# Attention kernel, batch next to the last: its two grams are completed by an exchange through DRAM instead of by TensorE transposes

**Profiler page.** How to read it: one execution, slowest core, us unless ns; L and a number is a source line. 1 busy time by engine, 2 the same in 40 slices (tenths; PEclk the granted TensorE clock), 3 DMA queues, 4 the chain that set the end, 5 groups by cost and what they waited for, 6 DMA issues and landing times.

```text
span 963.8 us, 13258 instructions
## 1 busy us (share of the span) xinstructions
PE 955.7 (99%) x4818; PEld 828.5 (86%) x4818; DVE 696.8 (72%) x1954; ACT 323.0 (34%) x632; POOL 146.0 (15%) x155
## 2 busy tenths in 40 slices
PE   9999999999999999999999999999999999999997
PEld 8888888988888888888988889888888988889886
DVE  4467868767785777858777786777868777685588
ACT  5333243232422423243232432424243232432341
POOL 2002120021200212111021200212111021200231
PEclk9999999999999999999999999999999999999999
DMA  8332363442534534353442535434353442533001
GB/s 220 87 66 74 102 146 105 110 160 80 122 110 115 148 99 115 115 119 122 121 144 81 137 100 123 148 95 116 108 137 115 120 137 89 137 99 120 1 23 66
DMA packets 216016, 106.78 MB, mean 111 GB/s; under 512 B 140560, under 2 KB 187920, under 8 KB 215952
## 3 DMA queue, kind: packets, MB, share of 16 engines
q1 hardware_dynamic: 189504, 91.91, 34.4%
q10 hardware_dynamic: 26448, 14.04, 5.0%
HBM read 63.44 MB, written 42.47 MB: 110 GB/s over the span
## 4 chain that ended last, share of the span: by engine, by line
PE 98%; DMA 1%; DVE 1%; issue 0%; ACT 0%; POOL 0%; POOLq 0%; ACTq 0%; DVEq 0%
PE ring L345 24%; PE ring L347 24%; PE ring L346 24%; PE g_bank L345 8%; PE g_bank L347 8%; PE g_bank L346 8%; PE g_bank L340 1%; DMA off_turned<-off 0%; PE ring L340 0%; PE ring L498 0%; PE g_bank L388 0%; DMA off<-off_turned 0%; PE g_bank L383 0%; PE ring L419 0%; PE ring L422 0%
## 5 line engine op out<-in xcount | busy, mean ns | idle before, releaser
L785 DVE TENSOR_TENSOR zg_lo<-ring,zg_hi 128x512 fp32r<-128x512 f32 x64 | 43.9, 689 | 102.1 <-ACT zg_hi L612 102.0
L1252 POOL TENSOR_TENSOR rstd<-var_eps,neg_half 128x1 f32<-128x1 f32 x64 | 41.2, 644 | 417.4 <-DVE var_eps L1012 415.2
L345 PE MATMUL ring<-xT_hi,wlT_hi 128*128 128x512 f32 x256 | 101.2, 395 | 0.0
L345 PE MATMUL ring<-xT_hi,wgT_hi 128*128 128x512 f32 x252 | 100.2, 397 | 0.0
L347 PE MATMUL ring<-xT_hi,wlT_lo 128*128 128x512 f32 x256 | 99.7, 389 | 0.0
L346 PE MATMUL ring<-xT_lo,wlT_hi 128*128 128x512 f32 x256 | 99.7, 389 | 0.0
L345 PE MATMUL ring<-wvo_hi,xT_hi 128*128 128x512 f32 x256 | 99.7, 389 | 0.0
L347 PE MATMUL ring<-wvo_hi,xT_lo 128*128 128x512 f32 x256 | 99.6, 389 | 0.0
L346 PE MATMUL ring<-wvo_lo,xT_hi 128*128 128x512 f32 x256 | 99.6, 389 | 0.0
L346 PE MATMUL ring<-xT_lo,wgT_hi 128*128 128x512 f32 x252 | 98.5, 391 | 0.0
L347 PE MATMUL ring<-xT_hi,wgT_lo 128*128 128x512 f32 x252 | 98.2, 390 | 0.0
(11 more groups left out here) (145 smaller groups left out, 2215.8 us busy)
## 6 DMA issues: line engine op xcount, KB each, us to landing
xb<-in_x_dram SPq DMA_DIRECT2D x60, 256.0 KB, 4.5
out_dram<-y SPq DMA_DIRECT2D x60, 256.0 KB, 2.0
k_turned<-ag SPq DMA_DIRECT2D x56, 256.0 KB, 2.5
y<-in_x_dram SPq DMA_DIRECT2D x14, 1024.0 KB, 7.1
off_turned<-off SPq DMA_DIRECT2D x28, 384.0 KB, 2.3
al<-k_turned SPq DMA_DIRECT2D x112, 64.0 KB, 2.2
al<-k_turned ACTq DMA_DIRECT2D x112, 64.0 KB, 2.7
off<-off_turned SPq DMA_DIRECT2D x56, 96.0 KB, 2.4
```

What stands on the lines that cost most here:

```text
L345: nc.tensor.matmul(psum, lh, rh, start=k == 0, stop=False)
L785: nc.vector.tensor_tensor(pair[1][:, i, :], bank[:, :], pair[0][:, i, :].bitcast(F32), ALU.subtract).then_inc(evacuated, 1)
L1252: nc.gpsimd.tensor_tensor(rstd[:, i:i + 1], var_eps[:, i:i + 1], neg_half[:, 0:1], ALU.pow)\
```

**Starting point.**

| what | value |
|---|---|
| median of 3 runs | 965.83 us (965.66 to 965.98) |
| profiled execution: time, span | 965.84 us, 963.8 us |
| PE, DVE, ACT, POOL busy | 955.7, 696.8, 323.0, 146.0 us |
| granted TensorE clock | 0.999 |
| chain that ended last, TensorE's share | 98% |
| `off_turned<-off` (store), median us to landing | 2.3 |
| `off<-off_turned` (fetch), median us to landing | 2.4 |
| `y<-in_x_dram` (1024 KB), median us to landing | 7.1 |

**Computes.**

```python
z_l = einsum('bnd,ed->bne', h, W_lang)
z_g = einsum('bnd,ed->bne', h, W_grav)
v   = einsum('bnd,ed->bne', h, W_V)
zn  = z_l / maximum(norm(z_l), EPS)
A_l = maximum(einsum('bnd,bmd->bnm', zn, zn), 0) * not_eye
d2  = maximum(sq + sq^T - 2 * einsum('bnd,bmd->bnm', z_g, z_g), 0)
A_g = exp(-d2 / (2 sigma^2)) * not_eye
K   = w_l * row_stochastic(A_l * mask) + (1 - w_l) * row_stochastic(A_g * mask)
out = einsum('bnm,bmd->bnd', K, v) @ W_O^T
x   = layernorm(x + out)
```

**Patch.** In `last_two` the batch next to the last stores, fetches and copies its two sets of mirror blocks as the loop does. The order of tiles, of ScalarE's steps and of VectorE's steps up to the scale of `al` becomes the loop's: those bodies are taken out of `batch` as `until_zl` and `until_scales`, and both callers use them. TensorE's `mirror` stays for the last batch, and K of both batches is still transposed by TensorE. The loads of the residual rows of the two last batches come behind the two exchanges in SyncE's queue.

```diff
-LAST = (BATCH[:5] + [BATCH[6], BATCH[5]] + BATCH[7:10]
+LAST = (BATCH[:10]
...
             def last_two(b, stream):          # sync
+                turn_off("g", b, gg_off)
+                turn_off("l", b, gl_off)
                 load_residual(b)
...
                 s.gram_g(0)                   # tensor
                 s.project("zg", 0)
-                s.mirror_g(0)
-                for i in range(1, T):
-                    s.project("zg", i)
+                s.hsq_as_rows(0)
+                s.project("zg", 1)
+                s.project("zg", 2)
                 s.gram_l(0)
-                s.project("zl", 0)
-                s.mirror_l(0)
+                s.project("zg", 3)
                 s.r_as_rows(0)
-                for i in range(1, T):
+                for i in range(T):
                     s.project("zl", i)
                 s.project("u", 0)
...
-                s.copy_off(0, gg_diag, gg_off)    # scalar
-                s.widen_hsq(0)
...
-                s.copy_off(0, gl_diag, gl_off)
...
+                until_zl(s)
                 s.hi("u", 1, 0, u[1])
...
-                    dve.wait_ge(gg_full, db + 1)
+                    dve.wait_ge(gg_full, 1)
...
-                        dve.wait_ge(gl_full, db + 1)
+                        dve.wait_ge(gl_full, 1)
...
-                s.diagonals(0, gg_rows, 0.5, hsq, gg_diag)   # vector
...
-                s.scale_of_al(0)
+                until_scales(s)
+                s.lo("zl", 1, 2, zl)
+                s.combine(0, 0)
+                s.lo("zl", 1, 3, zl)
                 s.lo("u", 1, 0, u[1])
-                for i in range(T):
+                for i in range(1, T):
                     s.combine(0, i)
```

More of the change, by code:

```diff
@@ L700, in scale_ag, with until_zl @@
                             .then_inc(ag_scaled, 1)
-            def batch(b, parity, stream):
-                s = Steps(b, stream)
+            def until_zl(s):
                 s.widen_hsq(0)
@@ L722, in batch @@
                     s.hi("zl", 1, i, zl)
+            def batch(b, parity, stream):
+                s = Steps(b, stream)
+                until_zl(s)
                 s.hi("u", 1, 0, u[1 - parity])
@@ L739, in last_two @@
                 s = Steps(b, stream)
-                s.copy_off(0, gg_diag, gg_off)
-                s.widen_hsq(0)
[L742 to L749, removed]
-                s.copy_off(0, gl_diag, gl_off)
[L751 to L756, removed]
+                until_zl(s)
                 s.hi("u", 1, 0, u[1])
@@ L1045, in normalise_half, with until_scales @@
                                             ALU.subtract, ALU.mult).then_inc(half_done, 1)
-            def batch(b, parity, stream):
-                s = Steps(b, stream)
-                u_next = u[1 - parity]
+            def until_scales(s):
                 s.diagonals(0, gg_rows, 0.5, hsq, gg_diag, turned=gg_off)
@@ L1075, in batch @@
                 s.scale_of_al(0)
+            def batch(b, parity, stream):
+                s = Steps(b, stream)
+                u_next = u[1 - parity]
+                until_scales(s)
                 s.combine(0, 0)
@@ L1120, in last_two @@
                 s = Steps(b, stream)
-                s.diagonals(0, gg_rows, 0.5, hsq, gg_diag)
-                s.lo("zg", 1, 0, zg)
-                s.exponents_row(0)
-                for i in range(T):
[L1125 to L1138, removed]
+                until_scales(s)
                 s.lo("zl", 1, 2, zl)
-                s.mask_al(0, 0)
-                s.mask_al(0, 1)
+                s.combine(0, 0)
                 s.lo("zl", 1, 3, zl)
-                s.mask_al(0, 2)
-                s.mask_al(0, 3)
-                s.scale_of_al(0)
                 s.lo("u", 1, 0, u[1])
-                for i in range(T):
+                for i in range(1, T):
                     s.combine(0, i)
```

**Forecast.** TensorE was taken to bound the kernel, with 98% of the chain that ended last. Removed transposes (1.31 us) and the removed pause (0.16 us) sum to 1.47 us, from 965.83 to 964.4 us, range 963.7 to 965.6.

**After the run.** The kernel needs nearly the same time, 0.15% less.

| | before | changed |
|---|---|---|
| median of 17 runs each | 965.91 us | 964.09 us |
| ratio to before, 95% interval | | 0.9985 [0.9979, 0.9991] |
| span of the profiled execution | 963.8 us | 962.2 us |

The kernel became 1.82 us faster by the medians; the interval of the ratio stands for 0.9 to 2.0 us. The two profiled executions differ by 1.6 us in span, and by 1.83 us in time (965.84 and 964.01 us). The 0.2 us between the two lie outside the span, and not by chance: time less span is 2.01 to 2.11 us in 21 executions of the kernel before and 1.81 to 1.94 us in the 17 of the changed kernel. What takes these 0.2 us is not shown.

A forecast was written before the change was run, and what follows sets the result against it.

The forecast's parts named there:

- What leaves TensorE: Changed batch: two groups of six mirror transposes leave TensorE's queue, 0.65 and 0.66 us of the chain, 1.31 us together.
- The pause before the last batch's first gram: TensorE's wait for the last masked `al` before that gram, 0.16 us, goes because the loop's order finishes the mask earlier.
- The sum: Transposes and pause together save 1.47 us of the kernel's time, giving 964.36 us.
- What the other engines take on costs nothing: Transposes and copies moved to VectorE and ScalarE fall where both have idle time, so add nothing by themselves.
- The shift reaches the end: Behind the changed batch, TensorE's products pace VectorE and GpSimd until the last batch's K, so the saving carries through.
- The exchange comes no later than in the loop: In the changed batch no load of x follows the exchange; in the loop it has about 0.5 us to spare.
- The way to slower: A 4.27 us store stalls TensorE 1.5 us, the second residual load adds 2 us: 967.9 us; slower by over 0.2%: 0.04.

**Why the prediction was right.**

Here the stage is the stretch from the first matmul of the changed batch's first gram to the first transpose of its K, and the exchange is the way of the mirror blocks through DRAM.

The main cause of the measured outcome is that TensorE lost twelve 128 x 128 transposes while it set the end: they account for 1.30 of the 1.55 us by which the stage became shorter (46.10 to 44.55 us). In the kernel before, the two groups of six took 0.65 and 0.66 us of the chain that ended last. With the new order kept and these transposes put back, the kernel took 966.10 us against 965.86 for the kernel before: no gain. With the exchange put into the old order it took 964.68 us: most of the gain. With 48 transposes added to the changed kernel it took 968.95 us, 4.86 more, where 48 times 0.109 us is 5.2. Another 0.2 us of the gain came from outside the profiled span; its cause stays open.

Point by point:

- **What leaves TensorE: 1.31 us.** Confirmed. From the first matmul of the next batch's `zg` to the first of its `u` in the stage the kernel before needs 30.47 us (874.33 to 904.80), the changed one 29.17 us (874.28 to 903.45), 1.30 us less.
- **The pause before the last batch's first gram: 0.16 us.** Confirmed in kind and a little small: the first matmul behind the pause also took 0.25 us to the next instead of 0.17, so 0.24 us was to be had. The order alone, with TensorE's transposes left in, shortened the stage by 0.22 us.
- **The sum: 1.47 us, 964.4 us.** The traces show 1.55 us in the stage and 1.6 us in the span. The medians differ by 1.82 us, with an interval of 0.9 to 2.0; the predicted 1.47 lies inside. What goes beyond 1.6 is time outside the span, for which the sum had no term: time less span is 2.01 to 2.11 us in the kernel before and in the variant with TensorE's transposes put back, and 1.81 to 1.97 us in the changed kernel and the three variants that have the exchange in this batch. It comes with the exchange; why is not shown.
- **What the other engines take on costs nothing.** Confirmed with the loop's order: VectorE worked 2.3 us more in the stage, and TensorE waited for nothing there. In the old order the exchange cost 0.32 us (below).
- **The shift reaches the end.** Confirmed: from the end of the stage to the issue of the last store the two kernels take 48.21 and 48.23 us, and the four variants tried 48.23 to 48.26 us, whatever the stage took.
- **The exchange comes no later than in the loop.** Right by a narrow margin: the exponents start 1.23 us ahead of the gram that waits for them, against 1.29 us in the loop. But the reason that the prediction gave, that no load of x follows the exchange, was not tested, and the two residual loads do follow the second exchange. What the runs show to matter is what goes ahead of it: with the two residual loads of 1 MB ahead in the queue, the store took 9.91 us, TensorE waited 6.64 us, and the kernel took 971.91 us. The Trainium skill, "DMA: Bandwidth & Descriptors", section "Queues, rings and completion order", says that each DMA engine takes the descriptors of one queue in ring order; the trace is in line with it, since the store landed at 884.94 us, after the loads ahead of it (about 879.0 and 883.9). That the three transfers merely shared the DMA engines is not ruled out by it.
- **The way to slower, 967.9 us, did not come.** It needed a late store and a residual load that holds up the second gram's fetch. The batch's two stores had a median of 2.6 us to landing, and the change itself puts both loads behind the exchange: SyncE issued the second gram's fetches at 892.78 us and the loads at 893.60 and 894.08. The second load took 9.3 us, and the second gram's masks were done 5.4 us before they were needed.

The order was undervalued. Without the exchange it is worth 0.22 us; with the exchange it decides whether the masks come in time. In the old order the exchange lengthened the pause by 0.32 us: in that trace's chain ScalarE's scalings (2.45 us) and mirror copies (0.98 us) stand ahead of a `zl` tile, and the masks wait behind that tile.

One execution is not a measurement of 1.5 us in this kernel. In a loop batch near 294 us the store of the exchange takes 4.0 to 4.5 us in five of the six traces, and TensorE then waits 0.9 to 1.2 us at 302 us; in the sixth, that of the new order with TensorE's transposes kept, the wait is absent and everything behind it stands 0.9 us earlier. So that trace's span of 962.6 us looks like a gain, though its median is 966.1 us. Lengths of a stage compare better than spans.

**What to carry to other kernels.**

Where one engine holds nearly the whole chain, the gain of a change is the queue time that leaves that engine, read from the chain, plus the pauses that go (here 1.30 and 0.24 of 1.55 us); the duration that a row gives to a pipelined instruction (0.27 us for a transpose here) is not that time (0.109 us). Before moving work from it to a longer way round, measure how early the result arrives where the loop already does this, and issue bulk transfers behind the exchange where they can wait. Check such small gains by the length of the stage, with everything behind it as the control.

**What the hardware showed that was not expected.**

After TensorE had waited 6.64 us for the late exchange, its clock was granted at 0.50 (1.2 GHz) between 889.4 and 894.0 us and at 1.00 (2.4 GHz) behind that. The 384-column matmuls followed each other every 0.32 us instead of 0.173, and the gram took 2.18 us longer (9.23 for 7.05): a third on top of the wait itself. The clock had fallen during the wait (a mean of 0.75 from 885.0 to 889.4 us). The Trainium skill, "TensorE: Matmul & The Clock Gate", Part 1, says that the clock of the array is halved when it has been idle; the trace agrees with 0.50. The pauses of 0.2 to 0.5 us in the other kernels left no such mark: the granted clock of the stage is 1.00 in the kernel before, in the changed one and in the three variants whose loads stay behind the exchange or that have no exchange there.
